# The third attention sub-layer in two halves with PSUM banks of their own, its weight, key and value products ahead of the transposes

### Which function is being tuned?

```python
x = x + tanh(g_xattn[2]) * _L2_xattn_ref(_layernorm(x), ctx, ctx, mask, Wq, Wk, Wv, wq_h, bq_h, wk_h, bk_h, wv_h, bv_h, Wo)
def _L2_xattn_ref(query, key, value, mask, ...):
    q, k, v = query @ Wq, key @ Wk, value @ Wv
    qh, kh, vh = q @ wq_h + bq_h, k @ wk_h + bk_h, v @ wv_h + bv_h   # width HD = 16
    scores = einsum('bsh,bth->bst', qh, kh) / sqrt(HD)
    scores = where(mask, -1e9, scores)
    out_h = softmax(scores) @ vh
    return tile(out_h, (1, 1, 16)) @ Wo
```

### What does the change do?

The queue that loads the small weights, and GpSimd's copy of the context, wait for the last up-products of the feed-forward layer before (`p_up`) where they waited for the end of its additions to x. On PE the folded weights, the keys and the values come first, ahead of the wait for x, in banks 6 and 7; 24 fillers stand behind them instead of 32. ScalarE copies the folded weights out before the layer's first `norm_rstd`. VectorE puts the bias on keys and values between the second and third group of the normalisation. Transposes and queries alternate by pairs of groups; scores, softmax, transposed probabilities, values and division are done for each batch row (half) by itself. The second half's probabilities and values lie inside the output loop: exponential at tile 1, transposes at tile 2, values at tile 3, division at tile 4. The fillers of 34 and 18 are replaced with two of 6. One semaphore per step replaces one per engine. Removed lines are left out below where the functions above show them.

```diff
@@ -247,7 +247,10 @@
         y_st = [sem("y_st0"), sem("y_st1")]
         fetched = [sem(f"fetched{g}") for g in range(NG)]
-        a2_pe, a2_act, a2_dve, a2_pool, in_a2 = (sem(f"a2_{n}") for n in ("pe", "act", "dve", "pool", "in"))
+        a2_w, a2_wc, a2_kv, a2_kvb, a2_mask, a2_pool, in_a2 = (sem(f"a2_{n}") for n in ("w", "wc", "kv", "kvb", "mask", "pool", "in"))
+        a2_q, a2_qc, a2_s, a2_min, a2_max, a2_sub, a2_exp, a2_ptr, a2_pt, a2_av, a2_rs, a2_oh, a2_tr, a2_ot, a2_proj = (
+            sem(f"a2_{n}") for n in ("q", "qc", "s", "min", "max", "sub", "exp", "ptr", "pt", "av", "rs", "oh", "tr", "ot", "proj"))
+        A2_Q, A2_S, A2_PTR, A2_AV, A2_TR, A2_PROJ = (4, 5, 4, 5), (6, 7), (0, 5), (1, 3), (0, 6), (1, 2)
         SLOT = {"11": 0, "12": 1, "21": 2, "22": 3}
         BACK = (1, 2, 4, 0, 5, 3, 1, 2)
@@ -421,7 +424,7 @@
                         load_unit(e, quarter, quarter % 2)
             def load_attn2(n):
-                sp.wait_ge(x_done, NT * n)
+                sp.wait_ge(p_up, 12 * 2 * UNITS)
                 sp.dma_start(wh[:, :, :, :], a["attn2_heads"].rearrange("i (k p) j -> p i k j", p=P)).then_inc(in_a2, 16)
                 sp.dma_start(bh[:, :], a["attn2_bias"]).then_inc(in_a2, 16)
                 sp.dma_start(bvh[:, :], row(a["L2_xattn_bv_h"], HD)).then_inc(in_a2, 16)
@@ -646,7 +649,7 @@
                 ffn1(N["ffn1"])
             if "attn2" in N:
-                pool.wait_ge(x_done, NT * N["attn2"])
+                pool.wait_ge(p_up, 12 * 2 * UNITS)
                 for r in range(2):
                     pool.tensor_copy(ctxD[:, :, :, r, :], ctxT[:, :, :].rearrange("p k (b s) -> p k b s", b=B)).then_inc(a2_pool, 1)
                 pool.memset(vh[:, :, HD:HD + 1], 1.0).then_inc(a2_pool, 1)
@@ -1151,59 +1154,97 @@
                 ffn1(N["ffn1"])
             def attn2(n):
...
                 pe.wait_ge(in_wat, 64 * WAT[2])
                 pe.wait_ge(in_a2, 48)
                 for i in range(3):
                     for c in range(KD):
                         for k in range(KD):
...
+                            last = mm(ps[:, 6, (i * KD + c) * HD:(i * KD + c + 1) * HD], wat[:, i, k, c * P:(c + 1) * P],
                                       wh[:, i, k, :], k == 0, k == KD - 1)
...
+                last.then_inc(a2_w, 1)
+                pe.wait_ge(a2_wc, 1)
                 pe.wait_ge(a2_pool, 2)
                 for k in range(KD):
...
+                    mm(ps[0:HD, 7, 0:P], wqkv[:, 1, k, :], ctxT[:, k, :], k == 0, k == KD - 1)
                 for b in range(B):
                     for k in range(KD):
                         last = mm(ps[:, 6, b * HD:(b + 1) * HD], ctxD[:, k, b, :, :], wqkv[:, 2, k, :], k == 0, k == KD - 1)
...
+                last.then_inc(a2_kv, 1)
+                pe.wait_ge(x_done, NT * n - 2)
+                fill(0, 24)
+
+                def turn(g):
+                    pe.wait_ge(ln_done, NT * n + GROUP * (g + 1))
+                    if g >= 2:
+                        pe.wait_ge(xt_done, NG * n + g - 1)
+                    for t in range(GROUP):
+                        for k in range(KD):
+                            last = pe.transpose(ps[:, g % 2 * 2 + k, t * P:(t + 1) * P],
+                                                lnx[:, g * GROUP + t, k * P:(k + 1) * P], ident[:, :])
+                    last.then_inc(tr_done, 1)
+
+                def query(g):
+                    pe.wait_ge(xt_done, NG * n + g + 1)
+                    if g >= 2:
+                        pe.wait_ge(a2_qc, g - 1)
                     for k in range(KD):
...
+                        last = mm(ps[0:HD, A2_Q[g], :], wqkv[:, 0, k, :], xT[:, k, g * GT:(g + 1) * GT], k == 0, k == KD - 1)
+                    last.then_inc(a2_q, 1)
+
+                def scores(h):
+                    pe.wait_ge(a2_qc, 2 * (h + 1))
+                    pe.wait_ge(a2_kvb, 3)
+                    for t in range(TB):
+                        i = h * TB + t
+                        last = mm(ps[:, A2_S[h], t * S2:(t + 1) * S2], qhT[:, i * P:(i + 1) * P], khT[:, h, :], True, True)
+                    last.then_inc(a2_s, 1)
+
+                def turn_probs(h):
+                    pe.wait_ge(a2_exp, h + 1)
+                    for q in range(PAIRS // 2):
+                        i = h * TB + 2 * q
+                        last = pe.transpose(ps[:, A2_PTR[h], q * P:(q + 1) * P], sc[:, 0, i:i + 2, :], ident[:, :])
+                    last.then_inc(a2_ptr, 1)
+
+                def values(h):
+                    pe.wait_ge(a2_pt, h + 1)
+                    for q in range(PAIRS // 2):
+                        for r in range(2):
+                            half = slice(r * S2, (r + 1) * S2)
+                            last = mm(ps[:, A2_AV[h] + r, q * (HD + 1):(q + 1) * (HD + 1)], pt[half, h * PAIRS // 2 + q, :], vh[half, h, :], True, True)
+                    last.then_inc(a2_av, 1)
+
+                turn(0)
+                turn(1)
+                query(0)
+                query(1)
+                turn(2)
+                turn(3)
+                scores(0)
+                query(2)
+                query(3)
+                fill(3, 6)
+                turn_probs(0)
+                scores(1)
+                values(0)
+                fill(0, 6)
                 for i in range(NT + 1):
+                    if i == 2:
+                        turn_probs(1)
+                    if i == 3:
+                        values(1)
                     if i < NT:
+                        pe.wait_ge(a2_oh, 2 * (i // TB + 1))
                         if i >= 2:
...
+                            pe.wait_ge(a2_ot, i - 1)
+                        pe.transpose(ps[:, A2_TR[i % 2], 0:P], oh8[:, i, :, :], ident[:, :]).then_inc(a2_tr, 1)
                     if i > 0:
...
+                        pe.wait_ge(a2_ot, i)
                         if i > 2:
                             pe.wait_ge(x_done, NT * n + i - 2)
...
+                        if i == 1:
+                            pe.wait_ge(a2_mask, 1)
+                        mm(ps[:, A2_PROJ[(i - 1) % 2], 0:D], ot8[:, (i - 1) % 2, :], wo8[:, :], True, True).then_inc(a2_proj, 1)
                 fill(7, 40)
             if "attn2" in N:
@@ -1442,6 +1483,8 @@
                 high(2 * UNITS - 1, "22")
                 high(2 * UNITS - 1, "21")
                 act.preload_act_table_set("natural_log_exp_and_others")
+                act.wait_ge(a2_w, 1)
+                act.activation(wqkv[:, :, :, :], ps[:, 6, 0:3 * KD * HD].rearrange("p (i k j) -> p i k j", i=3, k=KD), ACT.Copy).then_inc(a2_wc, 1)
                 for g in range(NG):
                     norm_rstd(n + 1, g)
@@ -1516,19 +1559,42 @@
                 ffn1(N["ffn1"])
             def attn2(n):
...
+                def query(g):
+                    act.wait_ge(a2_q, g + 1)
+                    act.activation(qhT[:, g * GT:(g + 1) * GT], ps[0:HD, A2_Q[g], :], ACT.Identity, bias=bh[:, 0:1]).then_inc(a2_qc, 1)
+
+                def copy(g):
+                    act.wait_ge(tr_done, NG * n + g + 1)
+                    act.activation(xT[:, :, g * GT:(g + 1) * GT], ps[:, g % 2 * 2:g % 2 * 2 + 2, :], ACT.Copy).then_inc(xt_done, 1)
+
+                def exps(h):
+                    act.wait_ge(a2_sub, h + 1)
+                    tiles = slice(h * TB, (h + 1) * TB)
+                    act.activation(sc[:, 0, tiles, :], sc[:, 0, tiles, :], ACT.Exp).then_inc(a2_exp, 1)
+
+                def probs(h):
+                    act.wait_ge(a2_ptr, h + 1)
+                    act.activation(pt[:, h * PAIRS // 2:(h + 1) * PAIRS // 2, :], ps[:, A2_PTR[h], :].rearrange("p (q t) -> p q t", q=PAIRS // 2),
+                                   ACT.Copy).then_inc(a2_pt, 1)
+                copy(0)
+                copy(1)
+                query(0)
+                query(1)
+                copy(2)
+                copy(3)
+                query(2)
+                exps(0)
+                query(3)
+                probs(0)
                 for i in range(NT):
...
+                    if i == 1:
+                        exps(1)
+                    if i == 2:
+                        probs(1)
+                    act.wait_ge(a2_tr, i + 1)
+                    if i >= 2:
+                        act.wait_ge(a2_proj, i - 1)
+                    act.activation(ot8[:, i % 2, :], ps[:, A2_TR[i % 2], 0:P], ACT.Copy).then_inc(a2_ot, 1)
                     if i in (7, 11, 15):
                         norm_rstd(n + 1, (i - 7) // 4)
@@ -2072,44 +2138,51 @@
                 ffn1(N["ffn1"])
             def attn2(n):
+                def bound(h):
+                    dve.wait_ge(a2_s, h + 1)
+                    dve.tensor_tensor(sc[:, 0, h * TB:(h + 1) * TB, :], ps[:, A2_S[h], :].rearrange("p (t s) -> p t s", t=TB),
+                                      bmask[:, 0:TB, :], ALU.min).then_inc(a2_min, 1)
+                    dve.wait_ge(a2_min, h + 1)
```

(91 more changed lines are left out.)

### Where does the old version spend its time?

The page is one execution under the profiler, slowest core; times in us unless marked ns, Lnnn a source line. Parts: engine busy times, 40 slices in busy tenths (PEclk is TensorE's granted clock), DMA queues, the critical chain, the costliest instruction groups (busy, mean ns, idle before and its releaser), DMA issues.

```text
span 2088.3 us, 33806 instructions
## 1 busy us (share of the span) xinstructions
PE 1940.0 (93%) x10989; PEld 1649.6 (79%) x10989; DVE 1452.1 (70%) x2464; ACT 1052.0 (50%) x1901; POOL 716.2 (34%) x732
## 2 busy tenths in 40 slices
PE   7789996998999999999999999999898995998993
PEld 4579995886888888888888888888668994887993
DVE  4947775778777777777777777777754665665664
ACT  5238883445455554555545555455334772442771
POOL 3012332345434434543543443452002321331331
PEclk9989998999999999999999999999989997997997
DMA  3045662000010000000000000040104433003554
GB/s 119 4 141 189 199 191 93 2 1 31 16 30 30 15 30 30 24 21 30 30 15 30 30 15 30 30 136 26 43 28 145 153 109 97 1 1 96 158 155 134
DMA packets 113573, 138.87 MB, mean 66 GB/s; under 512 B 15332, under 2 KB 101606, under 8 KB 113504
## 3 DMA queue, kind: packets, MB, share of 16 engines
q1 hardware_dynamic: 105952, 121.70, 18.6%
q0 software_dynamic: 7552, 16.24, 2.6%
HBM read 117.22 MB, written 24.90 MB: 68 GB/s over the span
## 4 chain that ended last, share of the span: by engine, by line
PE 81%; DVE 9%; ACT 4%; issue 3%; DMA 2%; SPq 0%; POOL 0%; ACTq 0%; DVEq 0%; POOLq 0%
PE ps L664 43%; PE ps L914 10%; PE ps L915 10%; PE ps L916 10%; PE ps L671 3%; PE ps L843 1%; ACT ps L1482 1%; DVE bn L1577 1%; ACT wsplit L1456 1%; DVE xs L1664 1%; DVE wsplit L2037 1%; PE ps L1114 1%; PE ps L1073 1%; DVE h_lo L2018 1%; ACT h_hi L1486 1%
## 5 line engine op out<-in xcount | busy, mean ns | idle before, releaser
L664 PE MATMUL ps<-h_hi,wsplit 128*128 128x512 f32 (+3 forms) x2016 | 589.0, 350 | 1.8 <-DVE xT L1807 1.3
L664 PEld LDWEIGHTS ps<-h_hi,wsplit 128*128 128x128 f32 x2016 | 366.9, 188 | 48.2 <-DVE xT L1807 1.8
L664 PE MATMUL ps<-h_lo,wsplit 128*128 128x512 f32 (+3 forms) x1008 | 352.2, 349 | 0.0
L552 POOL TENSOR_TENSOR wsplit<-wraw,zero 128x256 fp32r<-128x256 f32 (+2 forms) x160 | 151.7, 964 | 501.4 <-PE ps L916 411.5
L1379 ACT ACTIVATE lnx<-ps 128x512 f32<-128x512 f32 x384 | 229.0, 597 | 106.5 <-PE ps L916 64.0
L664 PE MATMUL ps<-xTh,wsplit 128*128 128x256 f32 (+2 forms) x992 | 254.7, 311 | 8.2 <-DVE h_lo L2018 4.3
L1807 DVE TENSOR_TENSOR xT<-xT,ps 128x1024 f32<-128x1024 f32 x124 | 151.5, 1221 | 121.8 <-PE ps L664 121.8
L1388 ACT ACTIVATE h_act<-h_act 128x512 f32<-128x512 f32 x192 | 120.8, 629 | 210.0 <-DVE h_act L1785 209.7
L1392 ACT ACTIVATE h_hi<-ps 128x512 fp32r<-128x512 f32 x256 | 152.5, 596 | 146.6 <-PE ps L664 145.3
L2018 DVE TENSOR_TENSOR h_lo<-ps,h_hi 128x256 fp32r<-128x256 f32 (+2 forms) x248 | 117.7, 475 | 151.1 <-ACT h_hi L1486 150.0
L1794 DVE TENSOR_TENSOR ps<-h_act,ps 128x512 f32<-128x512 f32 x256 | 177.6, 694 | 45.4 <-PE ps L916 30.9
(11 more groups left out here) (283 smaller groups left out, 3775.2 us busy)
## 6 DMA issues: line engine op xcount, KB each, us to landing
wraw<-in_L_w SPq DMA_DIRECT2D x124, 512.0 KB, 3.6
wraw<-in_L_ffn_Wg SPq DMA_DIRECT2D x32, 256.0 KB, 2.7
wraw<-in_L_ffn_Wu SPq DMA_DIRECT2D x32, 256.0 KB, 3.1
wraw<-in_L_ffn_Wd SPq DMA_DIRECT2D x32, 256.0 KB, 3.6
x_tok<-lnx SPq DMA_DIRECT2D x12, 512.0 KB, 3.9
lnx<-y_tok SPq DMA_DIRECT2D x12, 512.0 KB, 6.3
y_tok<-lnx SPq DMA_DIRECT2D x3, 2048.0 KB, 13.8
wat<-in_attn SPq DMA_DIRECT2D x16, 256.0 KB, 5.0
```

The source lines that it names most:

```text
L552: return pool.tensor_tensor(out_, in_, zero[:, :].to_broadcast(shape), ALU.add)
L664: return pe.matmul(out_, lhsT, rhs, start=start, stop=stop)
```

### How fast was the old version?

| | |
|---|---|
| median of three runs | 2086.86 us |
| profiled execution | 2090.12 us |
| its span | 2088.3 us |
| PE busy | 1940.0 us (93%) |
| VectorE (DVE) busy | 1452.1 us (70%) |
| ScalarE (ACT) busy | 1052.0 us (50%) |
| PE's share of the chain that ended last | 81% |

### What was predicted before the run?

PE, VectorE and ScalarE take turns in one chain, so time taken out shortens the whole span. The loop starting about 18 us earlier, less 2.7 us given back inside it, gives 15.3 us: 2071.5 us, range 2066 to 2079.

### Faster or slower?

Faster: a run takes 0.79% less time than it did.

The kernel after took 2069.38 us (median of five runs, 2068.0 to 2075.98) against 2091.12 us for the kernel before (five runs): a ratio of 0.9921, 95% interval 0.9896 to 0.9946, which is 16.5 us of 2091. (The ratio is the one on record with its interval; the quotient of the two medians alone is 0.9896.) A second series on another occasion (six runs of the kernel after, 17 of the kernel before) gave 2073.74 against 2085.56 us, a ratio of 0.9942, interval 0.9919 to 0.9965, or 12.1 us. The profiled execution of the kernel after took 2068.28 us, its span is 2066.3 us.

A forecast was written before the change was run, and what follows sets the result against it.

The forecast's parts named there:

- The start of the loop: Third attention, from normalisation start to first output transpose, a chain of 40.6 us: the loop starts about 18 us earlier.
- Weight, key and value products ahead of the wait for x: Products and handovers between 1510.79 and 1516.41 move to where PE waits for x: 5.6 us leave the chain.
- The halves: Ahead of the loop: first softmax runs beneath queries 2 and 3, not behind all scores with 34 fillers (5.57 us).
- The fillers: Before the transposes of the normalised tokens: 24 instead of 32, at 0.16 us each, saving 1.3 us.
- The give-back in the loop: Inside the output loop: second division (1.2 us) and PE's wait for exponential and values (about 1.5 us) cost 2.7 us.
- The clock: PE's granted clock, 0.73 in the queries before: the new order raising or lowering it is worth some 3 us either way.

### Why was the prediction right, and which of its steps was not?

The change made the kernel faster because it shortened PE's chain in the third attention: 54.1 us from the start of the normalisation to the end of the output loop became 41.5 us, and a second profile of the same kernel gave 41.5 again. The order of the work made most of that gain, as three measured steps show. The kernel before with only the products of constant weights, and the loads and copies they need, moved ahead of the wait for x took 47.4 us for the stage in place of 54.1. The two halves, with the second one wholly ahead of the output loop, brought it to 39.3 us (the kernel measured there also has the fewer fillers of the change, which by themselves gave 1.1 us). Moving the second half into the loop then cost 2.2 us. The sum, 12.6 us, agrees with the second series of times (a ratio of 0.9942, 12.1 us). The prediction was 2071.5 us, 15.3 less than before, with a range of 2066 to 2079; the medians were 2069.38 and 2073.74 us.

The start of the loop. The prediction let the first output transpose come 18 us earlier; it came 18.2 us earlier (40.57 us became 22.41). Two parts make this up:

- Weight, key and value products ahead of the wait for x. The prediction gave them 5.6 us. Done alone, they took 6.6 us from the stretch ahead of the loop, and undone alone they gave back 6.9 us. The size was nearly right, its make-up was not: only 3.9 and 4.4 us were order. When they were moved alone, PE then waited 1.1 us for ScalarE's copy of the last transposed group; in both cases the fillers, now behind the products, held the transposes back by 0.5 and 0.9 us. The other 2.9 and 2.5 us were the queries running at a higher granted clock, which this term of the prediction did not have: that the sums came out near 5.6 is in part luck.
- The halves. They did the rest: with the products put back behind the transposes, the stretch ahead of the loop still fell from 40.57 to 29.32 us, and the whole stage from 54.1 to 48.4. The first softmax needs two groups of queries only and runs beneath the other two, where the kernel before had PE do 5.6 us of fillers. Of these 11.3 us 2.7 were not saved but put off: that much longer the stretch became when the second half was done ahead of the loop.

Of the 18.2 us, 4.0 are the same matmuls at a higher clock: the queries took 7.2 us for 9.90 and the scores 4.0 for 5.34. The prediction had taken the queries at the full-clock rate in its steps and the scores at their old rate.

The fillers. The prediction counted 1.3 us for eight fewer at the start. The first transpose of the normalised tokens came only 0.4 us earlier after the start of the normalisation (2.9 us, then 2.5), as the fillers now begin behind the products; with the products put back behind the transposes it came after 1.6 us, the full 1.3 earlier. Fewer fillers alone, in the old order, took 1.1 us from the stage and left the time where it was (ratio 1.0003).

The give-back in the loop. This step failed in size. The prediction let the second half's exponential, values and division cost 2.7 us inside the loop; the loop grew from 13.56 to 19.11 us, by 5.5. Of this 2.4 us were the granted clock, 0.50 (1.2 GHz) from 1526.9 to 1536 us behind 1.91 us in which PE waited for VectorE's division: with 14 more fillers in that place the loop took 16.73 us. Against the 14.19 us of the loop without the second half, that makes 2.5 us for the second half's work, close to the 2.7. What the step left out was the clock behind the wait; the prediction had it only as 3 us either way for the whole stage. Nor did the place inside the loop gain anything: with the second half ahead of the loop the stage took 39.3 us, with it inside and the 14 fillers more 39.2, and in the change as made 41.5.

The clock. The prediction allowed 3 us either way. The granted clock rose from 0.79 to 0.96 ahead of the loop and fell from 0.94 to 0.75 in it, and over the whole third attention it rose from 0.83 to 0.86. The first pair of profiles, though, differed by 22.0 us where the third attention gives 12.6. Another 8.0 us lay in a stretch some 320 us later, the same work at 0.97 in place of 0.75. The unchanged kernel ran that stretch in 33.8 us in one profile and 42.7 us in the next, so the change has no hold on it. That the first median came out so near 2071.5 us is partly luck of this kind, and the honest size of the change lies nearer 12 than 16 us, against 15.3 forecast. The runs sorted by the granted clock of the whole execution say the same: at 0.966 and above the medians are 2069.4 us (6 runs of the change) and 2081.6 (14 of the kernel before), at 0.963 and below 2077.4 (3) and 2090.7 (21), so 12.2 and 13.3 us. The Trainium skill, page "TensorE: Matmul & The Clock Gate", section "What's actually happening", says that the slow start of the same kernel varies from run to run with the phase of the activity monitor. This case's two profiles of one kernel agree in kind, with 8.9 us between them, in a stretch in the middle of a kernel. That the phase is what differs, no run here shows.

### What carries over to other kernels?

Take out of a serial stage first what doesn't need its late input, and put it where the engine waits: here the products with constant weights. Splitting the rest in two pays where one half's vector work can run under the other half's matmuls: here 8.0 us of a stage of 47.4, by two profiles that both have the products ahead (the one with halves also has the fewer fillers, worth 1.1 us by themselves). Putting the second half into a loop that VectorE already paces hid nothing; in the loop of the kernel before, VectorE was busy for 11.4 of 13.6 us, and for 5.93 of the last 6. Where a half leaves PE idle ahead of such a loop, look at the clock behind the wait: 1.9 us of idle cost 2.4 us there. Cut both profiles at the same events and compare the stage before believing a difference of the whole times: 12.6 us were the change, 8.0 us were a clock that comes and goes.

### What did the runs show that was not expected?

- Moving small products also moved the granted clock of what follows. The same queries of all four groups took 9.90 us with the narrow products right in front of them, and 7.04 us with the products moved ahead of the fillers. In the three profiles with the products in front (the kernel before, it with fewer fillers, the change with the products put back) these queries took 8.7 to 9.9 us in all, in the five with the products ahead 7.0 to 7.2. Whether the narrow matmuls do it or the short waits between them, which moved with them, no run separates.
- Fillers can be worth their clock even where they shorten no wait. In front of the output loop of the change, 14 more of them took 2.4 us off the loop. In the kernel before, six in place of 34 left 4.22 us of idle PE, and the next eight transposes took 1.97 us for 1.04, and the 32 products with the values behind them 3.60 us for 1.96. The queries and scores ahead of that place were 1.2 and 1.6 us faster, so the kernel as a whole did not lose by it.
- One stretch of 34 us can be 8 to 9 us longer from one execution to the next of the same kernel, at a clock of 0.72 to 0.75, with two clusters and nothing between 35.4 and 41.8 us in eight profiles. The kernel before ranged from 2079.44 to 2093.28 us in 27 runs.
